# State-space scan by pairs of states in half-time banks, and linear attention's output additions inside the next tile's attention

**Profile.** How to read it: one execution, slowest core, us unless ns; L and a number is a source line. 1 busy time by engine, 2 the same in 40 slices (tenths; PEclk the granted TensorE clock), 3 DMA queues, 4 the chain that set the end, 5 groups by cost and what they waited for, 6 DMA issues and landing times. The chain is left out here.

```text
span 2461.6 us, 34193 instructions
## 1 busy us (share of the span) xinstructions
PE 2098.5 (85%) x11722; PEld 1178.2 (48%) x11723; DVE 1633.8 (66%) x2169; ACT 1065.0 (43%) x2036; POOL 599.3 (24%) x411
## 2 busy tenths in 40 slices
PE   0579998986799978989989999967989989599777
PEld 0245554543363435545545555643645656354333
DVE  8699999993133116878878882126657869747755
ACT  1266666663120003434434442214868879533221
POOL 0000000000111721010010000056667889600000
PEclk9989999996899999999999999987889989889889
DMA  2513040311200536264263232166111112310001
GB/s 98 201 44 138 26 138 27 121 31 39 106 1 5 205 120 210 94 220 161 94 216 128 96 98 72 60 208 175 31 36 36 45 39 58 102 50 16 17 0 51
DMA packets 115049, 222.38 MB, mean 90 GB/s; under 512 B 11760, under 2 KB 28656, under 8 KB 114928
## 3 DMA queue, kind: packets, MB, share of 16 engines
q1 hardware_dynamic: 95216, 152.58, 18.7%
q0 software_dynamic: 19712, 68.17, 8.0%
HBM read 140.89 MB, written 79.82 MB: 90 GB/s over the span
## 5 line engine op out<-in xcount | busy, mean ns | idle before, releaser
L1793 DVE TENSOR_TENSOR_SCAN v_h<-v_dA,bank 128x512 f32<-128x512 f32 x256 | 293.6, 1203 | 100.0 <-PE bank L1580 73.3
L1484 POOL TENSOR_TENSOR v_hC<-v_h,v_c 128x1024 f32<-128x1024 f32 x128 | 300.3, 2368 | 87.1 <-DVE v_h L1793 66.5
L1200 PE MATMUL bank<-wg,xgT 128*128 x640 | 211.9, 475 | 28.4 <-DMA wd<-in_WdT 28.4
L1221 PE MATMUL bank<-wd,hT 128*128 (+1 forms) x480 | 221.3, 596 | 9.2 <-DVE hT L1295 9.2
L1206 PE MATMUL bank<-wu,xgT 128*128 x640 | 202.9, 460 | 0.0
L1200 PEld LDWEIGHTS bank<-wg,xgT 128*128 128x128 f32 x640 | 125.0, 196 | 123.1 <-issue 74.9
L1711 ACT ACTIVATE v_dA<-v_delta,v_A 128x512 f32<-128x512 f32 x256 | 163.4, 711 | 0.7
L655 ACT ACTIVATE prob<-bank,nmax 128x128 f32<-128x128 f32 (+3 forms) x256 | 131.5, 530 | 41.8 <-DVE nmax L731 41.8
L1257 ACT ACTIVATE xgT<-bank 128x512 f32<-128x512 f32 x80 | 47.8, 597 | 233.2 <-PE bank L1193 233.2
L169 POOL TENSOR_TENSOR wka_p<-wka_eu,wka_f 128x512 f32<-128x512 f32 x28 | 36.8, 1316 | 436.3 <-ACT wka_eu L164 436.3
L1206 PEld LDWEIGHTS bank<-wu,xgT 128*128 128x128 f32 x640 | 115.7, 191 | 51.4 <-issue 0.7
(11 more groups left out here) (343 smaller groups left out, 4201.6 us busy)
## 6 DMA issues: line engine op xcount, KB each, us to landing
Xe_scratch<-zeros SPq DMA_DIRECT2D x16, 1280.0 KB, 11.6
xg<-Xe_scratch SPq DMA_DIRECT2D x80, 256.0 KB, 2.8
Ye_scratch<-ys SPq DMA_DIRECT2D x80, 256.0 KB, 2.0
v_c<-C_scratch SPq DMA_DIRECT2D x64, 256.0 KB, 3.2
wg<-in_WgT POOLq DMA_DIRECT2D x16, 704.0 KB, 5.7
wu<-in_WuT POOLq DMA_DIRECT2D x16, 704.0 KB, 7.1
wkb_f<-in_f SPq DMA_DIRECT2D x32, 256.0 KB, 2.8
wd<-in_WdT POOLq DMA_DIRECT2D x16, 512.0 KB, 7.7
```

The source lines that it names most:

```text
L1200: mm = pe.matmul(ps_g[p][:, 0:I], xgT[p][:, c, :], wg[:, bass.ds(par * GW + c * I, I)], start=c == 0, stop=c == NC - 1)
L1221: mm = pe.matmul(ps_y[:], hT[p][0:w, j, :], wd[0:w, bass.ds(par * DW + j * C, C)], start=j == 0, stop=j == len(IJ) - 1)
L1484: pool.tensor_tensor(hC[m % 2][:, two, :], h[m % 2][:, two, :], ring[m % RING][:].rearrange("p (o t) -> p o t", o=1).to_broadcast([P, 2, T ...
L1793: dve.tensor_tensor_scan(h[m % 2][:, c, :], dA[m % 2][:, c, :], ps_d[k % FILLS][:], 0.0, ALU.mult, ALU.add).then_inc(v_h, 1)
```

**Starting point.**

| | span or window (us) | PE busy | DVE busy | ACT busy | POOL busy | granted clock |
|---|---|---|---|---|---|---|
| whole kernel | 2461.6 | 2098.5 | 1633.8 | 1065.0 | 599.3 | 0.935 |
| state space | 1725 to 1826 | 96.75 | 61.54 | 79.43 | 72.87 | 0.91 |
| state space | 1826 to 1926 | 93.74 | 65.60 | 75.41 | 71.67 | 0.90 |
| state space | 1926 to 2026 | 87.61 | 76.27 | 83.71 | 83.94 | 0.94 |
| state space, its end | 2026 to 2136 | 95.62 | 100.19 | 90.74 | 102.27 | 0.97 |
| linear attention | 2136 to 2250 | 93.19 | 72.88 | 41.35 | 6.33 | 0.86 |
| linear attention | 2250 to 2350 | 84.04 | 53.75 | 25.36 | 5.50 | 0.90 |
| linear attention | 2350 to 2461 | 79.76 | 65.31 | 23.46 | 11.03 | 0.91 |

**Computes.**

```python
# state space: u is the convolved gate, B_ and C_ have 16 states, one set for each row b of 4
delta = softplus(dt @ dtproj_w.T + dtproj_b)
deltaA = exp(delta[..., None] * A)                        # A = -exp(A_log)
deltaBu = delta[..., None] * B_[:, :, None, :] * u[..., None]
def step(h, inp):
    dA, dBu, c = inp
    h = dA * h + dBu
    return h, einsum('bdn,bn->bd', h, c)
x = x + scan(step, ...) + u * D_skip
# linear attention: at every time step the 4 rows attend to one another, in 16 heads
x1 = silu(x_prev * conv_w[:, 0] + x_gated * conv_w[:, 1])
q, k, v, g = silu(x1 @ Wq), x1 @ Wk, x1 @ Wv, x1 @ Wg     # q and k get a rotation
o = (((q_routed @ k_routed.T) * tril) @ v)                # the router picks 1 of 2 from v
o = (o - mean(o)) / sqrt(var(o) + eps)
x = x + (silu(g) * o) @ Wout
```

**Modification.** In the state-space stage states go by pairs. One bank holds, for one chunk, half the time (256 steps) of both states of a pair; a fill is two matrix products of 256 columns, with the scaled identities of both states side by side as the moving operand. The scaled copies and the transposes are gone; ScalarE makes all scaled identities, for the next pair, between the exponentials of this one. Each scan is split into two of 256 steps, the second starting from the last value of the first; dA and h are held for one pair. GpSimd's preparations of a row are spread in halves. In linear attention the values are projected ahead of the router, and all four additions of tile t-1 stand inside `attend(t)`, for every t > 0; before, this held for the last tile alone.

```diff
-    SCALED = 2
+    PAIRS, HT = ALL // 2, T // 2
+
+    def hc_of(m):
+        return m // 2 * 4 + 3 + m % 2
...
-        bd = [sb(f"v_bd{s}", [P, NT - SCALED, P], stack=st) for s in range(2)]
-        scaled = [sb(f"v_sc{s}", [P, SCALED, C], stack=st) for s in range(2)]
+        bd = [sb(f"v_bd{s}", [P, NT, 2, P], stack=st) for s in range(2)]
...
+                for q in range(PAIRS):
+                    b, i = q // (NS // 2), q % (NS // 2)
                     for half in range(2):
-                        two = slice(half * 2, half * 2 + 2)
-                        pool.wait_ge(v_h, ZERO + m * NC + half * 2 + 2)
-                        pool.tensor_tensor(hC[m % 2][:, two, :], h[m % 2][:, two, :],
-                                           ring[m % RING][:].rearrange("p (o t) -> p o t", o=1).to_broadcast([P, 2, T]),
-                                           ALU.mult).then_inc(v_hc, 1)
+                        two = halves[half]
+                        for n in range(2):
+                            m = 2 * q + n
+                            if half == 0:
+                                pool.wait_ge(v_ring[m % RING], ZERO + m // RING * 16 + 16)
+                                if q:
+                                    pool.wait_ge(v_y, ZERO + m - 1)
+                            pool.wait_ge(v_h, ZERO + q * 16 + half * 8 + 7 + n)
+                            pool.tensor_tensor(hC[n][:, two, :], h[n][:, two, :],
+                                               ring[m % RING][:].rearrange("p (o t) -> p o t", o=1).to_broadcast([P, 2, T]),
+                                               ALU.mult).then_inc(v_hc, 1)
...
-                def fill(m, c):
-
-                    k = m * NC + c
-                    if m % NS == 0 and c == 0:
-                        pe.wait_ge(v_wf, ZERO + use_no["du", m // NS, NT - 1] + 1)
+                def fill(q, c, half):
+
+                    k = q * 2 * NC + c * 2 + half
+                    if q % (NS // 2) == 0 and c == half == 0:
+                        pe.wait_ge(v_wf, ZERO + use_no["du", q // (NS // 2), NT - 1] + 1)
                     if c == 0:
-                        pe.wait_ge(v_bd, ZERO + m + 1)
+                        pe.wait_ge(v_bd, ZERO + q * NT + half * 2 + 2)
                     if k >= FILLS:
-                        pe.wait_ge(v_h, ZERO + k - FILLS + 1)
-                    for tt in range(NT):
-                        there = ps_d[k % FILLS][:, tt * P:tt * P + P]
-                        if tt < SCALED:
-                            pe.transpose(there, scaled[m % 2][:, tt, c * P:c * P + P], ident[:])
-                        else:
-                            mm = pe.matmul(there, duT[m // NS % 2][:, tt, c * P:c * P + P], bd[m % 2][:, tt - SCALED, :],
-                                           start=True, stop=True)
+                        pe.wait_ge(v_h, ZERO + 2 * (k - FILLS + 1))
+                    bank = ps_d[k % FILLS][:].rearrange("p (n t x) -> p n t x", n=2, t=2)
+                    for tt in range(2):
+                        mm = pe.matmul(bank[:, :, tt, :], duT[q // (NS // 2) % 2][:, half * 2 + tt, c * P:c * P + P],
+                                       bd[q % 2][:, half * 2 + tt, :, :], start=True, stop=True)
                     mm.then_inc(v_f, 1)
 
                 def add_up(m):
...
                 def row(b):
-                    for n in range(NS):
-                        m = b * NS + n
-                        fill(m, 0)
-                        fill(m, 1)
-                        if m >= 2:
-                            add_up(m - 2)
-                        if n == 2:
-                            skip(b)
-                        fill(m, 2)
-                        for use in planned(b, n, 0):
-                            prepare(*use)
-                        fill(m, 3)
-                        for use in planned(b, n, 1):
-                            prepare(*use)
+                    for i in range(NS // 2):
+                        q = b * (NS // 2) + i
+                        for c in range(NC):
+                            for half in range(2):
+                                fill(q, c, half)
+                                if q and half == 0 and c >= 2:
+                                    add_up(2 * q - 4 + c)
+                                    if i == 1 and c == 3:
+                                        skip(b)
+                                if c % 2:
+                                    for use in planned(b, 2 * i + c // 2, half):
+                                        prepare(*use)
...
+                def diagonals(q, tt):
+                    b, i = q // (NS // 2), q % (NS // 2)
+                    if tt == 0:
+                        if i == 0:
+                            act.wait_ge(v_wf, ZERO + use_no["bt", b, 0] + 1)
+                        if q >= 2:
+                            act.wait_ge(v_f, ZERO + (q - 1) * 2 * NC)
+                    for n in range(2):
+                        ins = act.activation(bd[q % 2][:, tt, n, :], ident[:], ACT.Copy,
+                                             scale=bT[b % 2][:, tt, 2 * i + n:2 * i + n + 1])
+                    ins.then_inc(v_bd, 1)
+
...
                         for c in range(NC):
-                            act.activation(dA[m % 2][:, c, :], delta[b % 2][:, c, :], ACT.Exp, scale=A[:, c, n:n + 1]
-                                           ).then_inc(v_da, 1)
-                        for use in planned(b, n - 1, 1):
-                            take(*use)
-                        if m == 2:
+                            n = 2 * i - 1 + c // 2
+                            if c % 2 == 0:
+                                for use in planned(b, n, 0):
+                                    take(*use)
+                            if q:
+                                act.wait_ge(v_h, ZERO + (q - 1) * 16 + c * 4 + 4)
+                            for j in range(2):
+                                act.activation(dA[j][:, c, :], delta[b % 2][:, c, :], ACT.Exp,
+                                               scale=A[:, c, 2 * i + j:2 * i + j + 1]).then_inc(v_da, 1)
+                            if q + 1 < PAIRS:
+                                diagonals(q + 1, c)
...
-                        if m >= 2:
-                            dve.wait_ge(v_hc, ZERO + 2 * m - 2)
+                    for i in range(NS // 2):
+                        q = b * (NS // 2) + i
                         for c in range(NC):
-                            k = m * NC + c
-                            dve.wait_ge(v_da, ZERO + k + 1)
-                            dve.wait_ge(v_f, ZERO + k + 1)
-                            dve.tensor_tensor_scan(h[m % 2][:, c, :], dA[m % 2][:, c, :], ps_d[k % FILLS][:], 0.0,
-                                                   ALU.mult, ALU.add).then_inc(v_h, 1)
-                        if n == 1 and b:
+                            for half in range(2):
+                                k = q * 2 * NC + c * 2 + half
+                                times = slice(half * HT, half * HT + HT)
+                                dve.wait_ge(v_f, ZERO + k + 1)
+                                for n in range(2):
+                                    if half == 0:
+                                        dve.wait_ge(v_da, ZERO + q * 2 * NC + c * 2 + n + 1)
+                                        if q and c % 2 == 0:
+                                            dve.wait_ge(v_hc, ZERO + (q - 1) * 4 + c + n + 1)
+                                    else:
+                                        dve.wait_ge(v_h, ZERO + q * 16 + c * 4 + n + 1)
+                                    dve.tensor_tensor_scan(
+                                        h[n][:, c, times], dA[n][:, c, times], ps_d[k % FILLS][:, n * HT:n * HT + HT],
+                                        h[n][:, c, HT - 1:HT] if half else 0.0, ALU.mult, ALU.add).then_inc(v_h, 1)
+                        if i == 0 and b:
                             take(b - 1)
 
                 dve.wait_ge(v_in, ZERO + 80)
...
-    USES = ["d"] + ["v"] * L + ["k"] * L + ["g"] * L
-    ROUTER, VALUES, KEYS, GATES, END = 0, 1, 1 + L, 1 + 2 * L, 1 + 3 * L
+    USES = ["v"] * L + ["d"] + ["k"] * L + ["g"] * L
+    VALUES, ROUTER, KEYS, GATES, END = 0, L, 1 + L, 1 + 2 * L, 1 + 3 * L
...
                 def attend(t):
...
-                    if t >= 2:
-                        add(t - 2, 2)
-                        add(t - 2, 3)
                     for l in range(L):
...
                     do(dve.tensor_tensor(o[:, 3, :], vw[:, 0, :], vw[:, 1, :], ALU.add))
-                    if last:
+                    if t:
                         add(t - 1, 0)
...
                         own(dve.tensor_reduce(K["mu"][:, some[half]], part(o, half), AX.X, ALU.add))
+                    if t:
+                        add(t - 1, 1)
...
```

(104 more changed lines are left out.)

**Forecast.** No engine was taken as full in the state-space stage: TensorE nearest while preparing later rows, the scans near the end. State space 13 us slower, linear attention 24 faster: 2463 + 13 - 24 = 2452 us, range 2424 to 2480.

**After the run.** The edit cost 0.65% of the run time.

The change made the kernel slower: 2478.06 us median of 8 runs (2472.17 to 2486.20) against 2463.26 us (2456.55 to 2464.15), a ratio of 1.0065 with a 95% interval of 1.0048 to 1.0082. The profiled execution of after is the fastest of its eight, so its trace shows less of the loss (a span of 2470.5 us against 2461.6) than the medians do. One part of this is that its first scan starts 8.5 us earlier (1718.4 us against 1726.9); in the traces of the later runs it starts between 1721.7 and 1727.7 us.

What follows compares the result with a forecast made beforehand.

Steps and rivals of the forecast that it cites:

- state-space stage 13 us slower: State space: dearer fills (about 25 us in two rows, perhaps 5 later) and split scans (3), less 20 us of idle regained.
- linear attention 24 us faster: Linear attention, end of the chain: TensorE resumes earlier, about 21 us after VectorE's last tile limits, plus 3 from value order.
- The case on the other side: Fills take all 52 us, single buffers make engines wait: state space 40 slower, linear attention 20 faster, 2483 us; slower: 0.28.
- The step that failed: State space: no scaled copies on ScalarE, diagonals a pair ahead and GpSimd starting earlier take back 20 us of idle time.
- The columns: State-space fills by products alone: 0.2 us more for each of 256, 52 us of TensorE; about 25 show early, perhaps 5 later.
- The half scans: State space, VectorE: a fixed cost of about 0.07 us repeated 256 times, showing only where VectorE limits, 3 us.
- the additions' new place: Linear attention: TensorE resumes 12 us earlier, twice, 24 us together; VectorE's last tile then limits, leaving about 21.
- the values ahead of the router: Linear attention, order of projections: projecting values first gives 3 us more.

**Why the prediction was wrong.**

I had forecast 2452 us, faster, as the sum of a state-space stage 13 us slower and a linear attention 24 us faster. The kernel took 2478 us, slower by 14.8. In the traces the stage took 454.2 us in place of 409.1, 45 us more. The range, up to 2480 us, just held it, but the direction was wrong. The case on the other side that I named, 2483 us, was near in size, with a state space 40 us slower and a linear attention 20 us faster. Its reason, that all 52 us of columns show and that the single pair of buffers makes the engines wait for one another, is not what the runs showed.

**The main cause.** The change spread GpSimd's preparation of the next row in halves over pairs, and this put the last half of the product delta * u behind the ninth and tenth state of a row, just where TensorE comes to transpose it. TensorE, whose queue is in order, stood 18.2 us for it in the second and third row, with the fills that VectorE needed behind it. With nothing changed but those GpSimd instructions set up to one pair earlier, the kernel took 2458.45 us, 19.6 less, and the stage 25.5 us less. That is the largest part of the stage's 45 us, and more than the whole measured loss of 14.8 us. It is also more than the wait itself, because the granted clock fell with it: after each of the two waits TensorE worked on at a granted clock of 0.50 for over 5 us, 11 us in all, whose work would take half that at 1.00 (an estimate: 5.5 us lost). With the waits gone it did the same work of the stage in 8.6 us less busy time, at a granted clock of 0.97 in place of 0.94.

**The step that failed** was that the changes of plan on ScalarE and GpSimd ("the diagonals are ready a pair ahead, and GpSimd starts earlier") take back 20 us of VectorE's idle time. I counted the ends of waits that were to go and didn't compare the position of GpSimd's product with that of its consumer in TensorE's plan. The diagonals were indeed ready (TensorE's wait of 9.6 us for them went), but VectorE's wait for TensorE rose from 73.3 to 103.7 us. In place of 20 us taken back, the new place of GpSimd's product alone cost 25.5.

**The columns: mechanism right, size too large.** A fill takes 0.85 us where it took 0.66, as I had worked out. Of the 52 us I let 30 show, 25 of them in the first two rows. With the fills put back to their old cost (two transposes in place of half the products, the factor B left out there) the stage lost 14.3 us, and 13.1 us when the product was already early. In the first two rows it lost only 4 to 5 us. One reason is that TensorE then waited for VectorE, 26.0 us in place of 8.3. The other is the clock, which I had left out: with the old fills TensorE's granted clock in the stage was 0.90 in place of 0.94, and 0.93 in place of 0.97 with the product early, so its busy time fell by 35 us and not by the 54 that 256 fills at 0.21 us less would give. The new fills cost more columns and came with a higher clock; what causes the latter is not shown.

**The half scans: too small.** I had priced them at 0.07 us each, 3 us in all; no row stood behind the 0.07. Two halves take 1.22 us from start to start where a whole scan takes 1.11, so 0.11 us a scan. With the old stage's scans cut in two and nothing else (the second half starts from a constant), scans ran for 23.6 us more, the stage took 10.9 us more and the kernel 5.2 us. The Trainium skill, DVE: opcode table, instruction layouts, handler registers and perf-mode slots, section Datapath and trigger behaviour, says that the built-in scan runs at half throughput. The traces agree: 1195 ns for 512 steps and 662 ns for 256 are 2.1 ns a step, and VectorE's additions, 2291 ns for 2048 elements and 679 ns for 512, take 1.05 ns an element. Of the 0.11 us, 0.06 are the price of a start value read from memory, and 0.05 are repeated by every scan whatever its length.

**The linear attention: the sum right, its terms off.** I had forecast 24 us: 21 from the additions' new place, where they free TensorE's output banks earlier, and 3 from the values ahead of the router. Alone, this half gave 22 us (2441.2 us), and the step from VectorE's sums to TensorE's output blocks shrank from 14.3 to 2.7 us. In its trace the order of the projections gave 6.6 us, twice the forecast, and the additions 11.6 at the first output block, as forecast, but 7.7 at the next in place of 12; 5.6 us were lost again towards the end, where I had taken off 3. That the sum came out near 24 is in part luck.

Together in the stage: 25.5 us for the late product, 13.1 for the new fills and 6.5 left over, which are 45.1. The half scans alone cost 10.9 us in the old stage; whether the pairs' other effects give back the difference of some 4 us, or scatter makes it, no run here tells.

**What to carry to other kernels.**

When work is regrouped into larger steps, list for each cross-engine product where its producer and its consumer stand in their queues afterwards. "The same plan at a finer grain" can turn 10 us of slack into 8 us of wait, and on an in-order engine all that is queued behind waits too. A stall can cost more than its length: after 18.2 us of waits TensorE went on at half clock, and moving the product gave back 25.5. When an edit makes an engine's work cheaper, read its granted clock beside its busy time; here 256 fills at 0.21 us less took 35 us off it and not 54. Where two halves of a change touch different stages, compare each stage by its own marks; here a gain of 22 us hid more than half of a loss of 37.

**What was not expected of the hardware.**

A scan whose start value is read from memory took 0.723 us where one that starts from 0.0 took 0.662, for 256 steps each, and as much (0.721) when the value was a constant column nobody had just written. So these 0.06 us are the price of the operand and not of the dependence on the scan before.

The Trainium skill, Perfetto Trace Analysis, section Transposes, advises a transpose in place of a standard matmul. Here, for float32, two transposes of 128 columns took 0.21 to 0.27 us and two products of 128 columns 0.45 us in the fill before the change. But the stage with transposes in its fills ran at a granted clock of 0.90 where the one with products alone had 0.94, and at 0.93 against 0.97 with GpSimd's product early, so part of that gain was lost again.
